# Weight products of two latent attentions moved to the first stage, two heads per set in the decay attention

**Profile.** One profiled execution on the slowest core, in us unless ns is written; L12 is line 12 of the kernel. 1 busy time (PEld: TensorE's weight loads), 2 busy tenths in 40 slices (PEclk: granted clock), 3 DMA queues, 4 the chain that ended last, 5 costly groups with the idle time before them and its releaser, 6 DMA issues. The chain is left out here.

```text
span 2173.5 us, 24697 instructions
## 1 busy us (share of the span) xinstructions
PE 1679.8 (77%) x8584; PEld 1116.0 (51%) x8584; DVE 1048.2 (48%) x2557; ACT 477.0 (22%) x1000; POOL 540.9 (25%) x442
## 2 busy tenths in 40 slices
PE   3322879969977599699988869999488889889564
PEld 1111456646654366466667646645356656555343
DVE  5996753442357233266632427623267443444324
ACT  1000322221103122155412324410133010110121
POOL 3772233200003211211101111000650033333332
PEclk8765879987788699799977979999667799999677
DMA  2001223100032200400020000000300200000232
GB/s 78 12 12 42 113 95 112 68 15 0 0 144 92 86 20 20 188 2 1 1 92 1 0 15 1 1 1 0 164 1 2 96 0 1 0 0 0 66 113 87
DMA packets 41191, 94.76 MB, mean 44 GB/s; under 512 B 20208, under 2 KB 31808, under 8 KB 39296
## 3 DMA queue, kind: packets, MB, share of 16 engines
q1 hardware_dynamic: 34384, 73.11, 9.2%
q0 software_dynamic: 6704, 20.29, 2.7%
HBM read 71.01 MB, written 22.38 MB: 43 GB/s over the span
## 5 line engine op out<-in xcount | busy, mean ns | idle before, releaser
L893 PE MATMUL bank<-weights 32*128 32x512 f32 (+2 forms) x512 | 160.1, 620 | 11.2 <-DVE s_nmax L977 8.6
L958 ACT ACTIVATE weights<-bank 128x512 f32<-128x512 f32 (+2 forms) x256 | 122.1, 523 | 176.9 <-DVE bank L990 93.1
L906 PE MATMUL bank<-s_qm,weights 32*128 32x256 f32 (+2 forms) x1024 | 148.4, 387 | 8.1 <-ACT weights L958 7.7
L447 PE MATMUL bank<-weights,s_oT 128*128 128x256 f32 x384 | 101.7, 424 | 33.5 <-ACT s_oT L3687 16.1
L3395 PE MATMUL bank<-s_xT,weights 128*96 128x256 f32 x512 | 125.4, 391 | 0.7 <-ACT s_xT L438 0.7
L3345 POOL TENSOR_TENSOR s_rotated<-s_rotated,s_crossed 96x512 f32<-96x512 f32 x64 | 80.8, 1263 | 174.6 <-DVE s_crossed L3545 174.6
L103 POOL TENSOR_TENSOR s_norm_root_t<-s_norm_root_t,const 128x2 f32<-128x2 f32 x36 | 28.8, 800 | 376.2 <-DVE s_norm_root_t L383 376.1
L663 POOL TENSOR_TENSOR s_probs<-s_probs,s_sums 128x512 f32<-128x512 f32 x64 | 66.5, 1049 | 207.8 <-DVE s_sums L682 207.6
L974 DVE TENSOR_REDUCE s_nmax<-bank 128x2 f32<-128x512 f32 x128 | 82.6, 688 | 69.7 <-PE bank L893 68.8
L906 PEld LDWEIGHTS bank<-s_qm,weights 32*128 32x128 f32 x1024 | 105.6, 202 | 18.8 <-ACT weights L958 12.5
L3543 DVE TENSOR_TENSOR s_rotated<-bank,weights 96x512 f32<-96x512 f32 x64 | 43.9, 686 | 138.4 <-PE bank L3395 138.4
(11 more groups left out here) (337 smaller groups left out, 3606.1 us busy)
## 6 DMA issues: line engine op xcount, KB each, us to landing
weights<-in_weights_dram SPq DMA_DIRECT2D x2, 8704.0 KB, 24.1
weights<-in_weights_dram SPq DMA_DIRECT2D x1, 8350.5 KB, 23.9
weights<-in_weights_dram SPq DMA_DIRECT2D x1, 7351.5 KB, 20.2
weights<-s_slots SPq DMA_DIRECT2D x46, 129.0 KB, 3.0
s_slots<-s_zero POOLq DMA_DIRECT2D x2, 2944.0 KB, 16.2
weights<-in_weights_dram SPq DMA_DIRECT2D x1, 5046.5 KB, 16.2
weights<-in_weights_dram SPq DMA_DIRECT2D x1, 4819.0 KB, 15.0
weights<-s_choices SPq DMA_DIRECT2D x8, 512.0 KB, 5.3
```

What stands on the lines that cost most here:

```text
L447: last = self.nc.tensor.matmul(y[:, t, :], xT[:, k, t * P:(t + 1) * P], w[:, k, :], start=(k == 0), stop=(k == chunks - 1))
L893: self.nc.tensor.matmul(bank[:, 0:2 * keys], self.qT[r:r + 32, p, Q, qt * P:(qt + 1) * P], self.kblk[r:r + 32, p, Q, :, (qt + 1) * P - key ...
L906: last = self.nc.tensor.matmul(bank[:, at:at + hi - lo], self.kone[r:r + 32, p, Q, s, kt * P:(kt + 1) * P], self.qm[r:r + 32, z % 2, s, lo ...
L958: self.nc.scalar.activation(self.probs[:, u % self.RING, 0:width], self.st_banks[u % len(self.st_banks)][:, 0:width], ACT.Exp).then_inc(se ...
```

**Old kernel.**

| what | value |
|---|---|
| median of three runs | 2194.16 us |
| profiled execution | 2175.25 us, span 2173.5 us |
| busy over the span: PE, DVE, ACT, POOL | 1679.8, 1048.2, 477.0, 540.9 us |
| granted TensorE clock, mean | 0.84 |
| PE busy in 0 to 217 us (stage 0) | 62.86 us |
| decay stage on PE, late heads (613.85 to 615.46 us) | one head in 1.61 us |
| the same at the lower clock (564.50 to 567.49 us) | one head in 2.99 us |
| stage 10, one head of the rotation (1739.09 to 1741.99 us) | 2.90 us |
| DVE multiply of a decay head (line 2969) | 557 ns x64 |
| POOL add of a rotated head (line 3345) | 1263 ns x64 |
| weights of stages 7 and 10, each | 8704 KB, 24.1 us to landing |

**Computes.**

```
# sublayer 3, decay attention (16 heads of 16 numbers, b = 4, n = 256)
q, k, v, u = split(x @ W_qkvu.T);  q, k = silu(q), silu(k)
o[h] = ((q[h] @ k[h].T) * exp(-slope[h] * (i - j)) for j <= i) @ v[h]
y = rmsnorm(o * u) @ W_out         # gated, normalised, projected

# sublayers 7 and 10, latent attention (H = 16, K = 128, D_CQ = 192, D_C = 64, R = 64)
q   = x @ Wq.T                      # 256 -> 16 x 128
qc  = q[h] @ w_kc_q[h]              # 128 -> 192   (10: rotated by position here)
s   = (qc @ W_qr[h]) @ (kv @ W_kr[h]).T      # the queries and keys meet in R = 64
out = (softmax(s) @ kv) @ w_kc_kv[h].T @ Wo  # 64 -> 128 -> 256
```

**Patch.** The weight products of sublayers 7 and 10 (38 PSUM chunks) are formed in stage 0, in ten portions between its own steps. TensorE forms them in a ring of four banks, ScalarE (ACT) copies them out, and the results go to two DRAM tensors; the raw weights of 7 are loaded at the start of stage 0, those of 10 by ACT's queue in its second batch. Stages 7 and 10 load the products as their weights. Stage 0 is unrolled over the four batches.

The decay attention works on sets of two heads of different partition groups, whose score matmuls and whose value matmuls alternate, with four score banks and six weighted buffers; the two sums of the rms norm share the bank of the outputs. In stage 10 the second projection is done for two heads at a time, halves interleaved, with four rotated buffers in place of three.

```diff
...
-    L[7] = xattn_latent(*[w[f"L2_xattn_{n}"] for n in ("Wq", "w_kc_q", "w_kc_kv", "W_qr", "W_kr", "Wo")], False)
+    folds = {7: xattn_latent(*[w[f"L2_xattn_{n}"] for n in ("Wq", "w_kc_q", "w_kc_kv", "W_qr", "W_kr", "Wo")], False)}
...
+FOLDED = {7: {"Q": 2048, "OUT": 2048}, 10: {"BIG": 6144, "OUT": 2048, "QR": 2048, "qcos": 512, "qsin": 512}}
+
+LOADS = {n: {5: 2, 10: 3}.get(n, 1) for n in range(12)}
+
+FOLD_AT, FOLD_ROOM = (3200, 1536), (13312, 14336)
...
-                def score(i, h):
-                    pe.wait_ge(weighted_ready.sem, weighted_ready.at(i, h + 1 - len(s_banks)))
-                    r, m, j = 32 * (h % 8 // 2), h // 8, h % 2
+                def score_set(i, k):
+                    pe.wait_ge(weighted_ready.sem, weighted_ready.at(i, 2 * k + 2 - len(s_banks)))
                     for c in range(T):
-                        last = nc.tensor.matmul(s_banks[h % 3][:, c * S:c * S + S - c * P],
-                                                kblk[r:r + 32, m, j, c * P:(c + 1) * P],
-                                                q2T[r:r + 32, m, c * P:S], start=True, stop=True)
-                    last.then_inc(scored.sem, 1)
-
-                def value(i, h):
-                    pe.wait_ge(weighted_ready.sem, weighted_ready.at(i, h + 1))
-                    p, pair, j = weighted[:, h % 3, :], h // 2, h % 2
-                    r, at = 32 * (pair % 4), (pair // 4) * S
-
-                    nc.tensor.matmul(o_bank[r:r + 32, at:at + S], vpad[:, 0, pair, j, :], p[:, 0:S],
-                                     start=(j == 0), stop=False, skip_group_check=True)
-                    nc.tensor.matmul(o_bank[r:r + 32, at + P:at + S], vpad[:, 1, pair, j, :], p[:, S:W],
-                                     start=False, stop=(j == 1), skip_group_check=True).then_inc(valued.sem, 1)
+                        for at in (2 * k, 2 * k + 1):
+                            h = order[at]
+                            r, m, j = 32 * (h % 8 // 2), h // 8, h % 2
+                            last = nc.tensor.matmul(s_banks[at % 4][:, c * S:c * S + S - c * P],
+                                                    kblk[r:r + 32, m, j, c * P:(c + 1) * P],
+                                                    q2T[r:r + 32, m, c * P:S], start=True, stop=True)
+                            if c == T - 1:
+                                last.then_inc(scored.sem, 1)
+
+                def value_set(i, k):
+                    pe.wait_ge(weighted_ready.sem, weighted_ready.at(i, 2 * k + 2))
+                    for c in range(T):
+                        for at in (2 * k, 2 * k + 1):
+                            pair, j = order[at] // 2, order[at] % 2
+                            r, col = 32 * (pair % 4), (pair // 4) * S
+                            last = nc.tensor.matmul(o_bank[r:r + 32, col + c * P:col + S], vpad[:, c, pair, j, :],
+                                                    weighted[:, at % RINGS, c * S:c * S + S - c * P],
+                                                    start=(j == 0 and c == 0), stop=(j == 1 and c == T - 1), skip_group_check=True)
+                    last.then_inc(valued.sem, 1)
 
                 def tail(i, more):
                     pieces = early(i + 1) if more else []
 
                     acc.wait_emptied(pe, i, 4)
                     pe.wait_ge(keys_ready.sem, keys_ready.at(i, 1))
-                    for s in range(NH + 2):
-                        if s < NH:
-                            score(i, s)
+                    for s in range(SETS + 2):
+                        if s < SETS:
+                            score_set(i, s)
                         if s == 2:
                             acc.wait_emptied(pe, i, 3)
                             pe.wait_ge(o_taken.sem, o_taken.at(i, 0))
+                            pe.wait_ge(divided.sem, divided.at(i, 0))
                         if s >= 2:
-                            value(i, s - 2)
-                        if s >= NH // 2 and s % 2 == 0 and pieces:
+                            value_set(i, s - 2)
+                        if s >= 4 and pieces:
                             pieces.pop(0)()
...
-                    for h in range(NH):
-                        dve.wait_ge(scored.sem, scored.at(i, h + 1))
-                        dve.wait_ge(valued.sem, valued.at(i, h + 1 - 3))
-                        nc.vector.tensor_tensor(weighted[:, h % 3, :], s_banks[h % 3][:, 0:W], decay[:, h, :], ALU.mult)\
+                    for at in range(NH):
+                        dve.wait_ge(scored.sem, scored.at(i, at + 1))
+                        if at % 2 == 0:
+                            dve.wait_ge(valued.sem, valued.at(i, at // 2 + 1 - RINGS // 2))
+                        nc.vector.tensor_tensor(weighted[:, at % RINGS, :], s_banks[at % 4][:, 0:W], decay[:, order[at], :], ALU.mult)\
                             .then_inc(weighted_ready.sem, 1)
...
+class Folds:
+    RING = 4
+    def __init__(self, pg, ctx, banks):
...
+        self.room = [pg.arena[k][:, FOLD_AT[k]:FOLD_AT[k] + FOLD_ROOM[k]] for k in range(2)] if self.layers else []
...
+    def load(self, eng, m):
+        at, size = self.pg.where["raw"][m]["wo"]
+        eng.dma_start(self.room[1][:, 0:at], self.pg.dram[f"raw{m}"][:, 0:at]).then_inc(self.raw_loaded[m], 16)
+        eng.dma_start(self.room[0][:, 0:size], self.pg.dram[f"raw{m}"][:, at:at + size]).then_inc(self.raw_loaded[m], 16)
+    def shared(self, m, QR, OUT):
+        nc = self.nc
+        CQ, DC = 96, 64
+        qr, kr = self.raw(m, "qr", NH, 2 * CQ, rows=DC), self.raw(m, "kr", NH, DC, rows=DC)
+        kckv, wo = self.raw(m, "kckv", NH, DC), self.raw(m, "wo", NH, D)
+        def qr_fold(q, bank):
+            for h in range(4 * q, 4 * q + 4):
+                for half in range(2):
+                    at = ((h % 4) * 2 + half) * DC
+                    last = nc.tensor.matmul(bank[0:CQ, at:at + DC], qr[:, h, half * CQ:(half + 1) * CQ], kr[:, h, :],
+                                            start=True, stop=True)
+            return last
+        def out_fold(q, bank):
+            for pair in (2 * q, 2 * q + 1):
+                for j in range(2):
+                    last = nc.tensor.matmul(bank[j * DC:(j + 1) * DC, (pair % 2) * D:(pair % 2 + 1) * D],
+                                            kckv[:, 2 * pair + j, :], wo[:, 2 * pair + j, :], start=True, stop=True)
+            return last
+        chunks = [(lambda bank, q=q: qr_fold(q, bank), flat(QR[:, 4 * q:4 * q + 4, :, :]), CQ, 512) for q in range(4)]
+        return chunks + [(lambda bank, q=q: out_fold(q, bank), flat(OUT[:, 2 * q:2 * q + 2, :]), P, 512) for q in range(4)]
+    def plain(self, m):
+        nc, CQ, DC = self.nc, 96, 64
...
+        def mid_fold(q, bank):
+            for h in range(8 * q, 8 * q + 8):
+                for half in range(2):
+                    last = nc.tensor.matmul(bank[:, (h % 8) * DC:(h % 8 + 1) * DC], kcq[:, half, h, :], QR[:, h, half, :],
+                                            start=(half == 0), stop=(half == 1))
+            return last
+        def q_fold(q, bank):
+            k, quarter = q // 2, q % 2
+            for h in range(8 * quarter, 8 * quarter + 8):
+                last = nc.tensor.matmul(bank[:, (h % 8) * DC:(h % 8 + 1) * DC], wq[:, h, k * P:(k + 1) * P], MID[:, h, :],
+                                        start=True, stop=True)
+            return last
+        return self.shared(m, QR, OUT) \
+            + [(lambda bank, q=q: mid_fold(q, bank), flat(MID[:, 8 * q:8 * q + 8, :]), P, 512) for q in range(2)] \
+            + [(lambda bank, q=q: q_fold(q, bank), flat(Q[:, q // 2, 8 * (q % 2):8 * (q % 2) + 8, :]), P, 512) for q in range(4)]
+    def turned(self, m):
+        nc, CQ, DC = self.nc, 96, 64
...
+        def big_fold(h, bank):
+            for k in range(KD):
+                last = nc.tensor.matmul(bank[:, k * 2 * CQ:(k + 1) * 2 * CQ], wq[:, h, k * P:(k + 1) * P], kcq[:, h, :],
+                                        start=True, stop=True)
+            return last
+        return self.shared(m, QR, OUT) \
+            + [(lambda bank, h=h: big_fold(h, bank), flat(BIG[:, h, :, :]), P, KD * 2 * CQ) for h in range(NH)]
+    def tensor(self, pe, m, part):
+        base = self.first[m]
+        for c in part:
+            k = base + c
+            if c == 0:
+                pe.wait_ge(self.raw_loaded[m], 32)
+            if k >= self.RING:
+                pe.wait_ge(self.taken.sem, k + 1 - self.RING)
+            if c in (8, 10) and m == 7:
+                pe.wait_ge(self.taken.sem, k)
+            self.chunks[k][0](self.banks[k % self.RING]).then_inc(self.full.sem, 1)
+    def scalar(self, act, m, part):
+        base = self.first[m]
+        for c in part:
+            k = base + c
+            _, dst, rows, size = self.chunks[k]
+            act.wait_ge(self.full.sem, k + 1)
+            if m == 10 and c == 8 and 7 in self.layers:
+                act.wait_ge(self.stored[7], 16)
```

(151 more changed lines are left out.)

67 lines of the change are left out of this document (26 added, 41 removed).

**Forecast.** Outside stage 0 PE was taken to set the pace where the change acts, in stage 0 DVE and POOL; 2194 - 60 (products) - 32 (decay) - 22 (stage 10 pairs) + 15 (stage 0) = 2095 us, range 2055 to 2135.

**After the run.** The kernel now needs 6.3% less time.

The kernel with the change took 2052.01 us, the median of four runs (2049.32 to 2057.45), beside 2195.16 us for the kernel before on the same chip. The ratio is 0.9366, 95% interval 0.9311 to 0.9422: 6.3% faster. One of the four runs of before took 2171.02 us, which widens the interval. The profiled execution took 2050.31 us (before: 2175.25 us).

A forecast was written before the change was run, and what follows sets the result against it.

The forecast's parts named there:

- Products out of stages 7 and 10: Stages 7 and 10: removing the weight products takes 42.2 and 28.2 us off the path; 60 of the 70 us kept.
- DVE's key preparation: Stages 7 and 10: DVE's preparation of the keys, hidden so far, would now fall on the first batch.
- Stage 0, forecast 15 us more: Stage 0: some 67 us of added PE work and 23 us of ACT copies mostly fit in idle time; 15 us charged.
- the waits for the raw weights: Stage 0: first portion waits for an 8.7 MB load (24.1 us); stage 10's weights are waited for mid-stage; within the 15 us.
- ACT's copies ahead of the takes of q, k and v: Stage 0: 38 ACT copies of about 0.6 us precede takes for which POOL waits; part of the 15 us charged.
- Decay stage: Decay attention: alternating scores and values bring 1.61 us a head to about 1.15; 64 heads times 0.45 us, 32 us saved.
- three heads in 1.68 us: Decay stage before: three heads back to back, 0.56 us each, taken as showing that work in different groups partly overlaps.
- the heads at the lower clock: Decay stage: some of the 64 heads run at the lower clock; counted within the 32 us at 0.45 us a head.
- Stage 10's pairs: Stage 10, second projection: two heads writing different partitions overlap, saving about 0.35 us a head, 22 us in all.
- The base: Whole kernel: the 2194 us from which the forecast subtracts its gains and to which it adds stage 0's charge.

**Why the prediction had the sign right and the size too small.**

The measured time is 2052.01 us where 2095 us was forecast: 43 us too little gain. The main cause of the measured outcome is that TensorE (PE) runs two neighbouring heads at the same time when they lie in different partition groups, that is, when their matmuls use different rows or different columns of the array. Taken away alone, this overlap was worth 31.0 us in the decay attention (stage 3) and 38.8 us in the second projection of stage 10, together 70 of the 143 us. The rest comes in two parts. With only the weight products moved the kernel took 2154.85 us, beside 2200.58 us for the kernel before: 46 us, net of what they add in stage 0. With everything but the pairs of stage 10 it took 2090.78 us, beside 2195.56 us: 105 us, so the decay sets brought 59 us (to some 5 us, by which the two times of before differ). Of these 59 us 31 are the overlap; the other 28 us came with sets and buffers, which saved about 5 us of work at the full clock, and otherwise with a better granted clock, whose cause is open.

**Products out of stages 7 and 10, forecast 60 us: right.** Stage 7 went from 175.6 to 135.0 us, and with the products moved alone stages 10 and 11 went from 477.1 to 455.1 us; together 62.6 us. As forecast, DVE's key preparation came out of hiding, and it costs 2.8 us a stage.

**Stage 0, forecast 15 us more: 20.1 us measured, for another reason than the ones named.** The forecast named the waits for the raw weights and ACT's copies ahead of the takes of q, k and v. PE did wait for both loads, 9.5 us each time, but a run that left out seven eighths of the products for MID and Q, with every load, copy and store in place, brought stage 0 from 233.3 to 216.1 us. Traces whose stage 0 is the same lie between 229.4 and 233.5 us, so 13 to 17 us are PE's own: two runs of small matmuls, 13.89 us each, stand in order ahead of the transposes of the third batch, which came at 107.07 us (before: 89.20 us). So the waits and copies that the forecast named come to about 3 us here. PE was busy for 62.86 of 217 us before, but idle time of an engine is only free where the work put into it ends before the next thing that others wait for.

**Decay stage, forecast 32 us (0.45 us a head): the term that failed most; its mechanism held.** A set of two heads takes 1.62 us at the full clock where one head took 1.61 us, so it saves 0.80 us a head, not 0.45. The step that failed is the reading of three heads in 1.68 us as 0.56 us each, partly overlapped. The first two of the three share a group, and the third, in another group, runs almost wholly beside the second: from start to start the three took 1.60 us, and two heads of one group, measured later, take 1.50 us. With the two heads of each set put into the same group and everything else kept, a set took 2.91 us and the kernel 2082.97 us, 31.0 us over the change.
The forecast also took the heads at the lower clock for a small addition. There a set takes 3.01 us where one head took 2.99 us, which is 1.5 us saved a head. The decay sets brought 59 us by the medians, though the stage shrank by only 44.6 us between the profiles of before and after: the profiled execution of before had a better clock in that stage (0.81) than the run with the products moved alone (0.72, 202.9 us with the same code). The forecast has no term for a change of the clock in this stage. With both heads of a set in one group the stage ran at 0.84 and took 168.3 us, so a good part of its gain came without any overlap.

**Stage 10's pairs, forecast 22 us (0.35 us a head): mechanism right, size 39 us.** A pair comes every 4.64 us and two single heads take 5.80 us, 0.58 us a head. The second head's matmuls cost nothing (1.08 us for one head, 1.08 us for two). The first projections of a pair take 3.63 us where two single ones take 3.78 us (5.80 less twice 1.01); that this is because one change from the first projection to the second and back falls away per pair was not tried. With one head at a time and the fourth buffer kept, the kernel took 2090.78 us, and stages 10 and 11 took 455.2 us, as with three buffers (455.1 us), where they take 420.8 us in pairs.

The TensorEngine Tiling page of the Trainium skill says under "Theoretical Speedup" that a small dimension of up to 32 allows up to fourfold tiling and one of up to 64 up to twofold. The rows here show the twofold that two neighbours allow: 1.61 us to 0.81 us a head.

**The base.** The forecast started at 2194 us, which was a fair median: later runs of the kernel before had medians of 2195.56 and 2200.58 us.

**Left open.** Why the granted clock in the decay stage differs from run to run (0.72 to 0.84 over these kernels) was not tried; it leaves some 20 us of the gain of the decay sets without a shown cause. Nor was it tried whether the products for MID and Q cost nothing when cut into shorter portions.

**What to carry to other kernels.**

When a matmul uses few rows or few columns of the array, look at what runs directly before and after it: make the neighbour one that reads or writes another partition group, and count the second one as free rather than as partly hidden, as it was for all three shapes here (32 rows, 32 columns, 64 columns; more than two neighbours were not tried). A row of merged instructions must be split by group before it is divided by its count. When work is moved into another engine's idle time, set the length of each portion against the next instruction that others wait for, not against the sum of the idle time.

**What the runs showed of the hardware that was not expected.**

The order of two neighbouring heads in different groups did not matter. With both matmuls of one head before both of the other, scores and values of a set took 0.85 and 0.78 us, as in the alternating order (0.85 and 0.77), and the kernel took 2052.56 us. Each head has a matmul of 256 columns and one of 128. In that run's trace two 256-column records start within 0.1 us of each other, two more 0.3 to 0.4 us later, and all four start ahead of any 128-column record; within a set of one group the second such record starts 0.3 to 0.4 us after the first. So the two that start together belong to both heads, and what ran is not what the program listed. The trace does not tell whether the engine or a step before it made that order. The page TensorE: Matmul & The Clock Gate of the Trainium skill says, under "The mechanism" of its part on packing small matmuls, that matmuls start and end in strict order. Held to the order of the kernel's text, the second head's 256-column matmul would not have started before the first head's 128-column one; here it did, so the measurement decides, at least against the order of the kernel's text.

The same instructions took 183.0 and 202.9 us in the decay stage at granted clocks of 0.81 and 0.72, and stage 6, which the change does not touch, took 224.9, 218.6, 224.8 and 230.0 us at 0.92, 0.95, 0.93 and 0.90 in four traces. A difference of 20 us in one stage between two profiles can be clock alone; span times clock tells it apart (148 and 146 us; 207, 208, 209 and 207 us). After the change the decay stage has a lower mean clock (0.76) than in the trace of before (0.81) and is still 44.6 us shorter. The clock moves with the kernel and not only with the run: all four runs with both heads of a set in one group had a mean clock of 0.847 or 0.848, all four with the products moved alone 0.831 to 0.838.
